# Graph network block on one core: first convolution's aggregation issued inside the adjacency build, its dense part on its own

## What was changed

- PE issues the 25-matmul sum of tile t-1 behind the blocks of tile t, in two PSUM banks of its own; the blocks go through six banks instead of seven. The self count goes into a spare part of a bank.
- DVE makes the mean of tile t-2 behind the one-hots of tile t. The means go by DMA to HBM (`means_dram`), 64 kB a tile, and come back in two loads once the one-hot region is free: tiles 0 to 13, then the rest.
- The dense part of all 25 tiles is a loop of its own, without the copy of the self row (the transpose reads `x_sb`).
- The table rows lie by node (row src * 3 + type in place of type * 3125 + src), so that a tile's store writes 1.5 kB in one piece per node. The stores of the first five tiles are waited for ahead of the loads of the relational layer, and the other 20 come behind them.
- The first 12 one-hot instructions of the relational layer, and the two shifts of types ahead of them, are issued between the steps of the second convolution's trips 2 to 4. POOL's two small iotas wait for the tenth sum of the second convolution, not for the last.

The core of the diff:

```diff
--- before.py
+++ after.py
...
-        y_table = nc.dram_tensor("y_table", (R * N, F), F32).ap()
+        means_dram = nc.dram_tensor("means_dram", (N, F), F32).ap()
+        y_table = nc.dram_tensor("y_table", (N * R, F), F32).ap()
...
+        mean_out = slots((TILES * (FIELDS + 2) * KEYS + 2 * PLACES) // 2)([P, 2, F])
+        cols1 = slots()([F, SLOTS, 2 * 128])
+        means = pairs()([P, TILES, F])
+        MEANS_FIRST = PLACES * 2 * SPLIT[0] // (2 * F)
...
+        HOTS_FREED = FREED + -(-(P + PLACES + TILES * KEYS + 5 * PLACES * KEYS // 2) * 4 // (N * 2))
...
-        def pipeline(eng, step, peeled=1):
+        def pipeline(eng, step, peeled=1, tail=1, between=None):
...
+                    if between and isinstance(i, int) and i > DTRIPS - 1 - tail:
+                        between(i, k)
 
             trip(0, first=True)
             for i in range(1, peeled):
                 trip(i)
-            with eng.Fori(peeled, DTRIPS - 1) as i:
+            with eng.Fori(peeled, DTRIPS - tail) as i:
                 trip(i)
-            trip(DTRIPS - 1, last=True)
+            for i in range(DTRIPS - tail, DTRIPS):
+                trip(i, last=(i == DTRIPS - 1))
 
         def previous_use(b, ring):
 
...
-                sp.wait_ge(sums_ready, nth(DTRIPS, SLOTS - 1))
+                mean_rows = means_dram.rearrange("(t p) f -> p t f", p=P)
+
+                def store_mean(t, u):
+                    sp.wait_ge(mean_ready, t + 1)
+                    sp.dma_start(means_dram[bass.ds(t * P, P), :], mean_out[:, u, :]).then_inc(mean_stored[u], 16)
+
+                with sp.Fori(0, (TILES - 3) // 2) as i:
+                    for u in range(2):
+                        store_mean(i * 2 + u, u)
+                sp.wait_ge(first_used, TILES + 1)
+                for u in range(2):
+                    sp.wait_ge(mean_stored[u], 16 * (MEANS_FIRST // 2))
+                sp.dma_start(means[:, 0:MEANS_FIRST, :], mean_rows[:, 0:MEANS_FIRST, :]).then_inc(MEANS_IN[0], 16)
+                for t in range(TILES - 3, TILES):
+                    store_mean(t, t % 2)
+                sp.wait_ge(self_ready, TILES + 1)
+                sp.wait_ge(mean_stored[0], 16 * (TILES // 2 + 1))
+                sp.wait_ge(mean_stored[1], 16 * (TILES // 2))
+                sp.dma_start(means[:, MEANS_FIRST:TILES, :], mean_rows[:, MEANS_FIRST:TILES, :]).then_inc(MEANS_IN[1], 16)
+                sp.wait_ge(sums_ready, TILES)
                 sp.dma_start(wr.rearrange("o (r i) -> o r i", r=R), w_rel.rearrange("r o i -> o r i")).then_inc(WR_IN, 16)
                 def store_rows(i):
                     for k in range(SLOTS):
                         sp.wait_ge(y_kept, nth(i + 2, k))
                         sp.dma_start(
-                            y_table.rearrange("(r n) f -> n r f", r=R)[bass.ds((i * SLOTS + k) * P, P), :, :],
-                            y_slot[:, k, :].rearrange("p (r f) -> p r f", r=R)).then_inc(y_stored[k], 16)
-
-                with sp.Fori(0, DTRIPS - 2) as i:
-                    store_rows(i)
+                            y_table.rearrange("(n r) f -> n (r f)", r=R)[bass.ds((i * SLOTS + k) * P, P), :],
+                            y_slot[:, k, :]).then_inc(y_stored[k], 16)
+
+                store_rows(0)
                 sp.wait_ge(sums2_ready, FREED)
                 sp.wait_ge(rows_saved, 48)
                 sp.wait_ge(slots_saved, 16)
+                sp.dma_start(slots_in, slots_dram).then_inc(L1_IN, 16)
                 sp.dma_start(rows_in, rows_dram).then_inc(L1_IN, 16)
                 sp.dma_start(scales_in, scales_dram).then_inc(L1_IN, 16)
-                sp.dma_start(slots_in, slots_dram).then_inc(L1_IN, 16)
                 for k, v in enumerate((gamma, beta, run_mean, run_var)):
                     sp.dma_start(bn[:, k, :], v.rearrange("(a f) -> a f", a=1).partition_broadcast(P)).then_inc(BN_IN, 16)
-                for i in (DTRIPS - 2, DTRIPS - 1):
+                with sp.Fori(1, DTRIPS) as i:
                     store_rows(i)
...
-                pool.wait_ge(sums2_ready, nth(DTRIPS, SLOTS - 1))
+                pool.wait_ge(sums2_ready, HOTS_FREED)
...
-                    for g in range(GROUPS):
-                        n = min(4, TILES - 4 * g)
-                        act.wait_ge(blocks_ready, t * GROUPS + g + 1)
-                        copy(adj[:, one(t), 4 * g * P:(4 * g + n) * P],
-                             ps[0:P, g * BANK:g * BANK + n * P].rearrange("p (a f) -> p a f", a=1)).then_inc(blocks_kept, 1)
+                    for g in range(GROUPS - 1):
+                        act.wait_ge(blocks_ready, t * (GROUPS - 1) + (g + 1))
+                        copy(adj[:, one(t), 4 * g * P:(4 * g + 4) * P],
+                             ps[0:P, g * BANK:g * BANK + 4 * P].rearrange("p (a f) -> p a f", a=1)).then_inc(blocks_kept, 1)
                     act.wait_ge(self_ready, t + 2)
-                    copy(self_count[:, one(t)], ps[0:P, 7 * BANK:7 * BANK + 1]).then_inc(self_kept, 1)
+                    copy(adj[:, one(t), (TILES - 1) * P:TILES * P], ps[0:P, 0:P].rearrange("p (a f) -> p a f", a=1))
+                    copy(self_count[:, one(t)], ps[0:P, 4 * P:4 * P + 1]).then_inc(blocks_kept, 1)
                 act.wait_ge(W_IN, 16 * 9)
                 act.wait_ge(slots_saved, 16)
 
                 def first_conv(back, has):
-                    if has(0):
-                        t, k, _ = back(0)
-                        act.wait_ge(g_ready, t + 1)
-                        copy(row_x[0:P, k, :], x_sb[:, one(t), :].rearrange("p a f -> p (a f)")).then_inc(row_ready, 1)
                     if has(1):
                         t, k, _ = back(1)
+                        act.wait_ge(g_ready, t + 1)
                         act.wait_ge(turned, t + 1)
-                        copy(cols[:, k, :].rearrange("p (a n) -> p a n", a=2)[:, :, 0:P],
+                        copy(cols1[:, k, :].rearrange("p (a n) -> p a n", a=2)[:, :, 0:P],
                              conv_bank(k, 0, 256).rearrange("p (a n) -> p a n", a=2)[:, :, 0:P]).then_inc(cols_ready, 1)
                     if has(2):
                         t, k, _ = back(2)
                         act.wait_ge(h_ready, t + 1)
-                        nc.scalar.activation(row_m[:, k, 0:P], conv_bank(k, 256, 256 + P), ACT.Relu, bias=b1a[:])
-                        nc.scalar.activation(row_x[:, k, 0:P], conv_bank(k, 384, 384 + P), ACT.Relu,
+                        nc.scalar.activation(cols1[:, k, 0:P], conv_bank(k, 256, 256 + P), ACT.Relu, bias=b1a[:])
+                        nc.scalar.activation(cols1[:, k, 128:128 + P], conv_bank(k, 384, 384 + P), ACT.Relu,
...
-            V.scalar_tensor_tensor(out=rel_row, in0=typ_n, scalar=float(N), in1=src_n, op0=ALU.mult, op1=ALU.add)
+            V.scalar_tensor_tensor(out=rel_row, in0=src_n, scalar=float(R), in1=typ_n, op0=ALU.mult, op1=ALU.add)
...
-                with dve.Fori(1, TILES) as t:
+                def mean(t, u, fresh=False):
+
+                    s = t * 4
+                    sums = lambda a, b: bank(6 + u, a, b)[0:P, :]
+                    dve.wait_ge(sums_ready, t + 1)
+                    V.tensor_scalar(rstd[:, u:u + 1], sums(2 * F, 2 * F + 1),
+                                    self_count[:, one(t)], 1.0, ALU.add, ALU.max).then_inc(conv_step, 1)
+                    dve.wait_ge(conv_step, s + 1)
+                    V.reciprocal(rstd[:, u:u + 1], rstd[:, u:u + 1]).then_inc(conv_step, 1)
+                    dve.wait_ge(conv_step, s + 2)
+                    V.tensor_copy(deg_inv[:, one(t)], rstd[:, u:u + 1])
+                    V.tensor_tensor(self_inv[:, one(t)], self_count[:, one(t)], rstd[:, u:u + 1], ALU.mult)
+                    V.tensor_scalar(low[:, u, :], sums(F, 2 * F), rstd[:, u:u + 1],
+                                    1.0 / LOW, ALU.mult, ALU.mult).then_inc(conv_step, 1)
+                    dve.wait_ge(conv_step, s + 3)
+                    V.scalar_tensor_tensor(out=low[:, u, :], in0=sums(0, F), scalar=rstd[:, u:u + 1], in1=low[:, u, :],
+                                           op0=ALU.mult, op1=ALU.add).then_inc(conv_step, 1)
+                    dve.wait_ge(conv_step, s + 4)
+                    if not fresh:
+                        dve.wait_ge(mean_stored[u], (t - u) * 8)
+                    V.scalar_tensor_tensor(out=mean_out[:, u, :], in0=x_sb[:, one(t), :].rearrange("p a f -> p (a f)"),
+                                           scalar=self_inv[:, one(t)], in1=low[:, u, :],
+                                           op0=ALU.mult, op1=ALU.add).then_inc(mean_ready, 1)
+
+                def both_hots(t):
+
                     for h in range(2):
                         dve.wait_ge((first_used, self_ready)[h], t + 1)
                         tile_hot(t, h)
 
-                def mean(t, k):
-
-                    s = t * 4
-                    dve.wait_ge(sums_ready, t + 1)
```

(232 more changed lines are left out.)

## What the kernel has to compute

```python
def reference(x, src, dst, edge_type_3, edge_weight, ...):
    # first stage: two SAGE convolutions, F = 128, H = 150
    deg_inv = 1 / max(count of edges into node, 1), 0 where there are none
    def conv(h, Ws, Wn, b):
        return h @ Ws + (segment_sum(h[src], dst) * deg_inv) @ Wn + b
    y = conv(relu(conv(x, W_self1, W_neigh1, b1)), W_self2, W_neigh2, b2)
    x = layernorm(x + y)
    # second stage: relational messages
    msgs = 0
    for r in range(3):
        t = x[src] @ W[r].T
        if r == 1: t = t * (edge_weight + 1) * 0.5
        msgs += t * (edge_type == r)
    out = segment_sum(msgs, dst) + x
    out = relu((out - running_mean) * rsqrt(running_var + 1e-5) * gamma + beta)
    return layernorm(x + out)
```

## Where the time went without the edit

| | |
|---|---|
| median, lowest and highest of 3 | 793.2, 792.49, 795.12 us |
| profiled execution: time, span | 793.02, 791.3 us |
| busy: PE, DVE, ACT, POOL | 79%, 76%, 47%, 35% |
| mean granted TensorE clock | 0.893 of full |
| chain that ended last, largest lines | POOL L612 (gathers) 27%, PE L1496 9%, PE L1538 9%, DVE L1026 4% |
| gathers L612 | 216, 242.9 us busy (1124 ns each), 77.1 us idle before them, 76.8 of it "issue" |
| second convolution, PE L1538 | 625 matmuls |

### Profiler output for the unedited kernel

One profiled execution on the slowest core, in us unless ns is written; L12 is line 12 of the kernel. 1 busy time (PEld: TensorE's weight loads), 2 busy tenths in 40 slices (PEclk: granted clock), 3 DMA queues, 4 the chain that ended last, 5 costly groups with the idle time before them and its releaser, 6 DMA issues.

```text
span 791.3 us, 19125 instructions
## 1 busy us (share of the span) xinstructions
PE 623.3 (79%) x5755; PEld 570.1 (72%) x5755; DVE 598.5 (76%) x1346; ACT 368.7 (47%) x1293; POOL 276.6 (35%) x278
## 2 busy tenths in 40 slices
PE   0063166565768999999999959998989899898995
PEld 0031155555658999998999849988989888898885
DVE  4899899999994566665666686987768877788762
ACT  4100011488884333223333347657646575465742
POOL 3353000000000000000000037877777777777771
PEclk9996555568576999999999989999999999999999
DMA  3500000000000000000122411111111111111111
GB/s 100 62 5 3 36 0 0 34 0 0 0 0 0 2 1 0 0 1 11 32 58 55 136 55 46 41 55 49 52 53 56 53 46 53 56 56 53 46 55 33
DMA packets 36310, 27.60 MB, mean 35 GB/s; under 512 B 14088, under 2 KB 32315, under 8 KB 36267
## 3 DMA queue, kind: packets, MB, share of 16 engines
q0 software_dynamic: 7936, 14.66, 6.7%
q1 hardware_dynamic: 23579, 12.08, 5.5%
q10 hardware_dynamic: 4752, 0.33, 0.5%
HBM read 19.30 MB, written 7.76 MB: 34 GB/s over the span
## 4 chain that ended last, share of the span: by engine, by line
PE 36%; POOL 27%; DVE 15%; issue 13%; ACT 4%; ACTq 2%; DMA 2%; DVEq 1%; PEldq 0%; POOLq 0%
POOL big L612 27%; PE ps L1496 9%; PE ps L1538 9%; DVE pairs L1026 4%; PE ps L1456 3%; ACT big L662 3%; PE ps L1481 3%; PE ps L1549 2%; DVE big L998 2%; PE ps L1519 1%; PE ps L1520 1%; PE ps L1617 1%; DVE big L936 1%; ACT big L649 1%; DVE big L937 1%
## 5 line engine op out<-in xcount | busy, mean ns | idle before, releaser
L662 ACT ACTIVATE big<-ps 125x125 f32<-125x125 f32 (+3 forms) x864 | 265.4, 374 | 86.7 <-PE ps L1581 25.1
L612 POOL DMA_INDIRECT big<-y_table,big x216 | 242.9, 1124 | 77.1 <-issue 76.8
L558 POOL IOTA big<- 128x256 f16 (+4 forms) x6 | 4.7, 794 | 382.7 <-PE ps L1538 382.3
L1595 PE MATMUL ps<-big,x_sb 125*128 125x125 f32 x650 | 125.9, 275 | 0.0
L662 ACT ACTIVATE slots<-ps 128x125 f32<-128x125 f32 (+6 forms) x125 | 26.1, 247 | 170.3 <-PE ps L1456 107.5
L1595 PEld LDWEIGHTS ps<-big,x_sb 125*128 125x128 f32 x650 | 98.1, 191 | 3.9
L1579 PE MATMUL ps<-big 128*128 128x250 f16 x338 | 94.0, 281 | 6.8 <-DVE big L1178 6.7
L1593 PE MATMUL ps<-big 125*128 125x250 f16 x338 | 92.1, 272 | 4.7 <-ACT big L662 4.7
L1026 DVE TENSOR_TENSOR pairs<-slots 128x3584 bf16<-128x3584 f16 (+1 forms) x50 | 91.5, 1886 | 4.3 <-PE ps L1481 3.9
L1594 PE MATMUL ps<-big 125*128 125x250 f16 x338 | 91.1, 269 | 0.0
L1481 PE MATMUL ps<-pairs 128*128 128x125 bf16 x625 | 63.2, 276 | 34.5 <-ACT big L662 25.1
(11 more groups left out here) (224 smaller groups left out, 1062.7 us busy)
## 6 DMA issues: line engine op xcount, KB each, us to landing
y_table<-features SPq DMA_DIRECT2D x25, 187.5 KB
big<-y_table,big POOLq DMA_INDIRECT x216
x_sb<-in_x SPq DMA_DIRECT2D x1, 1562.5 KB
out<-big SPq DMA_DIRECT2D x12, 125.0 KB
slots_dram<-slots SPq DMA_DIRECT2D x1, 650.0 KB, 3.0
big<-slots_dram SPq DMA_DIRECT2D x1, 650.0 KB, 7.5
scales_dram<-big SPq DMA_DIRECT2D x2, 225.0 KB, 2.8
big<-scales_dram SPq DMA_DIRECT2D x1, 450.0 KB, 4.9
```

The costliest lines, as they stand in the source:

```text
L612: pool.indirect_dma_start(out=feat_t[:, u, j * F:(j + 1) * F], out_offset=None, in_=y_table, in_offset=bass.IndirectOffsetOnAxis(ap=idx_t[ ...
L662: copy = lambda o, a: nc.scalar.activation(o, a, ACT.Copy)
L1595: mm(ps[:, FULL:FULL + P], x1_self[:, u, :] if last else x_sb[:, b, :], a1[:, at, :], start=first, stop=last).then_inc(block_used, 1)
```

## Expected

DVE was taken to bound the fused stage, and the gathers' start the end. The terms -25 (fused and dense stages) + 4 (second convolution) - 3 (last store) = -24 us gave 769 us, between 757 and 783.

## Timing with the edit

The kernel now needs 3.1% less time.

The changed kernel takes 768.18 us (median of 4, 766.44 to 770.48) where the kernel before takes 792.85 in the same comparison: a ratio of 0.9686, 95% interval 0.9657 to 0.9715, about 25 us less. The profiled executions have spans of 768.1 and 791.3 us.

A forecast was written before the change was run, and what follows sets the result against it.

The forecast's parts named there:

- DVE stays the limit of the fused step, at 5.5 to 5.7 us a tile, the stage 144 us: Fused build and first convolution: 3.8 us of one-hots plus about 1.75 of mean a tile on DVE; stage about 144 us.
- PE needs 4.3 to 4.5 us a tile: Fused stage: at full clock, 2.79 us of sum plus about 1.5 us of blocks on PE for each tile.
- The trip of the means through HBM hides behind the first 14 tiles' dense work; dense part 53 us: Dense part: the means' round trip costs no time of its own; 25 x 1.98 + 4 = 53 us.
- Fourteen one-hot instructions in the second convolution hold PE up for 4 us: Second convolution: 14 more DVE instructions of about 1 us in its last 15 steps delay PE some 4 us.
- The last store lands 3 us sooner with 1.5 kB pieces: Last store before the relational layer's gathers: it took 6.04 us, expected 3 us less with 1.5 kB pieces.
- The end is set by when the gathers start, and they stay as they are: Relational layer: 216 gathers, starting once the last store has landed, set the end; the gathers themselves stay unchanged.

## Looking back

### Why the prediction held, and which of its terms did not

The main cause is overlap under DVE. In the build DVE was the limit: 3.6 us of one-hots in a mean step of 3.84 us a tile, while PE was busy 50 us of 76 at a granted clock of 0.66. The change puts PE's sum of 25 matmuls behind the blocks of the next tile. The step grows by the 2.0 us that the mean takes DVE, less the 0.2 us that DVE used to wait for PE at the low clock: from 3.84 to 5.65 us a tile. The first convolution's pipeline loses its sums. Build and first convolution took 222.35 us before and take 202.2 now, 20.2 of the span's 23.2 us. With the fusion alone undone, and all else as changed, this part took 247.3 us and the kernel 812.11 us, slower than the kernel before; some 20 us of that are sums that run at 3.6 us each, alone in their loop, where the old pipeline had 2.79, so that run shows where the gain lies and not its size. With only 12 of the 25 matmuls in each sum the step stayed at 5.65 us; with 0.73 us less for DVE in each mean it fell to 4.99 and the kernel to 753.53 us.

The forecast was 769 us, the kernel takes 768.18 us. Step by step:

- **DVE stays the limit of the fused step, at 5.5 to 5.7 us a tile, the stage 144 us.** Held: 5.65 us and 143.7 us. But the two terms of the step were off in opposite directions. The forecast took 3.8 us of one-hots, which is the old step with its waits (76 us for 20 tiles), and 1.75 us for the mean; they take DVE 3.6 and 2.0 us. The hit is partly luck.
- **PE needs 4.3 to 4.5 us a tile.** Too low, because the term for the sum was too small. PE's timeline shows a sum at 3.35 us in the fused loop and at 2.96 in the old pipeline, first in the kernel after, then in the kernel before:

```profile
199.99 3.35 PE L1544 MATMUL ps<-features,big 125*125 125x257 f16 x25
203.46 0.97 PE L1531 MATMUL ps<-pairs 128*128 128x125 bf16 x14
...
205.72 3.35 PE L1544 MATMUL ps<-features,big 125*125 125x257 f16 x25
```

```profile
253.63 2.96 PE L1496 MATMUL ps<-features,big 125*125 125x257 f16 x25
```

  The forecast's 2.79 us is the same old sum, counted only to the start of the next matmul; counted so, the looped sums took 3.25 us when PE set the pace. PE's own limit is about 5.0 us, the step that was reached when DVE had less to do. The error stayed hidden under DVE's 5.65; with 0.7 us more it would have cost time.
- **The trip of the means through HBM hides behind the first 14 tiles' dense work; dense part 53 us.** This step failed: the part took 58.4 us. The load of those 14 tiles stands in front of their dense work and cannot hide behind it. It took 11.45 us from issue, PE stood 4.03 us for it, and the first matmuls behind it ran at a granted clock of 0.50 (294.9 to 297 us). PE's longest waits between 276 and 360 us, with what ended them:

```profile
PE ps L1567 <- DMA pairs<-means_dram: 4.0, 1, 4.0
PE ps L1599 <- DVE pairs L1128: 2.6, 1, 2.6
```

  With four tiles loaded first the wait was gone, the part was 5.4 us shorter, which is the forecast's 53, and the kernel took 762.18 us. The load of 14 tiles moved 94 to 109 GB/s while it ran, with the 16 DMA engines busy 0.37 of the time in the mean (285 to 294 us). The Trainium skill ("DMA: Bandwidth & Descriptors", Anatomy of one DMA) gives about 2.0 us plus the bytes at 436 GB/s, fitted on GpSimd's path. For 875 kB that is an estimate of 4.1 us; this load was issued by SyncE, took 11.45 us, and the measurement decides.
- **Fourteen one-hot instructions in the second convolution hold PE up for 4 us.** This did not happen. The pitch is 3.49 us a tile with them, and also with them put back behind the stage; they filled DVE's slack almost exactly, as its timeline near the stage's end shows, the next step's first instruction starting as the one-hot ends:

```profile
434.40 0.23 DVE L1173 TENSOR_SCALAR big<-slots 125x128 f16<-125x128 f32 x1
434.55 0.95 DVE L1203 TENSOR_TENSOR big<-big 128x1536 f16<-128x1536 f16 x1
...
435.50 0.35 DVE L1145 TENSOR_SCALAR slots<-ps,deg_inv 125x128 f32<-125x128 f32 x1
```

  The stage is 1.6 us longer for another reason: its first 75 matmuls took 10.07 us in place of 8.40, at a granted clock of 0.57 from 349 to 353 us, after PE had stood 2.6 us. Of the seven changed kernels that were profiled, five show 10.07 us there, one 9.84 and one 8.40.
- **The last store lands 3 us sooner with 1.5 kB pieces.** It did not: 6.04 before, 5.58 after, 5.21 with the old layout put back, and 4.78 to 5.93 between runs of the new one. The landing time is mostly not the pieces.
- **The end is set by when the gathers start, and they stay as they are.** The first half held: with 216 gathers from there to near the end, a later first gather makes a later end. The second missed 4.1 us of the relational layer, most of it in one gather. The first gather took 4.90 us before, while DVE made one-hots from 460.35 to 471.6 us; with the one-hots made earlier it takes 1.04, and with them put back 4.84. The layer took 324.8 and 325.9 us in the two kernels with the long first gather, and 317.5 to 320.7 us in the six with the short one. The Trainium skill ("GPSIMD Engine Reference", Specifications) says that GpSimd and VectorE share their SBUF interfaces, with contention when a DVE instruction has two SBUF inputs; the one-hots have two, and the lengths of the first gather in these three runs agree. Contention is not the same for every gather, though. In the kernel after, one that ran beside a one-hot took 1.70 us, and a later one, which met one-hots too, 5.27:

```profile
454.54 1.08 DVE L1200 TENSOR_TENSOR big<-big 128x1792 f16<-128x1792 f16 x1
454.74 1.70 POOL L640 DMA_INDIRECT big<-y_table,big  x1 [0.30 <-issue]
...
471.02 5.27 POOL L640 DMA_INDIRECT big<-y_table,big  x1 [0.30 <-issue]
```

  Putting the one-hots back cost about 6 us in all.

So the total came out by errors that cancel: the fused and dense stages gave 20 us where 25 were forecast, the second convolution and the store together +1.1 where +1 was forecast out of two wrong terms, and the relational layer gave 4.1 us that were not in the sum. That the forecast lies within 1 us of the measured time is luck.

### What to carry to other kernels

When one engine sets the pace of a stage and another idles there, work for the idle engine moved in costs only what it brings to the pacing engine: here 70 us of sums left the old pipeline, and the build's step grew by 1.8 us a tile, 45 us over 25 tiles. Count the idle engine's work as it will run in the new loop, not as it ran in the old one; with sums of 3.25 us for 2.79 PE came within 0.7 us of setting the pace. Read what an engine does in a step from its instructions, not from the step divided out: 3.8 us held 0.2 us of waits. A transfer said to hide behind work must be ready before the first piece of that work: load the first few tiles alone.

### What the runs showed of the hardware

- 25 matmuls of 257 columns took 2.79 us in the old pipeline, with float32 matmuls between the sums and 15 of the 25 sums in a loop, and 3.40 us (136 ns each) back to back in a loop with one more instruction for each matmul, both at a granted clock of 1.00; written out, a sum took 2.79 us ahead of that loop. In the kernel after, the last sum, written out behind the fused loop, shows 2.98 us in the timeline, where those of the loop show 3.35:

```profile
287.94 2.98 PE L1544 MATMUL ps<-features,big 125*125 125x257 f16 x25
```

  That the sequencer falls behind, and catches up while long matmuls run, fits these numbers; no run isolated it.
- The first indirect DMA on GpSimd took 4.90 and 4.84 us where it began inside a series of DVE's float16 one-hots with two SBUF inputs, and 1.04 us in the six kernels where it did not. Both times it ended 0.9 us after the last one-hot (472.57 against 471.66 us, 454.31 against 453.41). Other indirect DMAs beside such one-hots took 1.70 us, and one 5.27; what decides between these is open.
- PE's granted clock was 0.57 from 349 to 353 us, after 2.6 us of standing still, but 1.00 from 337 to 341 us after a stop of the same length in the run with the shorter mean. What decides between the two is open.
